# VectorE copies the second PSUM bank of the position product and its tail in each query tile's last quarter, ScalarE the first bank

### What is the reference?

```
q, k, v = heads(x @ Wq + bq), heads(x @ Wk + bk), heads(x @ Wv + bv)
p = (positional_encoding(S, D) @ Wpos).reshape(S, H, dh)
content_score = einsum('bshd,bthd->bhst', q + u_bias, k)
pos_score = rel_shift(einsum('bshd,thd->bhst', q + v_bias, p))
attn = softmax((content_score + pos_score) / sqrt(D))
ctx = einsum('bhst,bthd->bshd', attn, v)
```

### What does the change do?

In a tile's last quarter ScalarE copies only the first 512 columns of `g_ps`, and VectorE copies the other 512 (counted by the semaphore `rest_copied`) and the 128 of `tail_ps` (`tail_copied`). The three loops of waits follow: the write to `g_tab` waits for all three copies, the next position product into `g_ps` for the first two, the next one into `tail_ps` for the tail. In VectorE's order the two copies stand behind `add_max` and ahead of `take_output`, in the step that begins a tile.

```diff
         @block.sync: def write_g(n):
                 sp.wait_ge(g_copied, n + 1)
+                if c == QT - 1:
+                    sp.wait_ge(rest_copied, t + 1)
+                    sp.wait_ge(tail_copied, t + 1)
         @block.tensor: def place(n, low_rows):
                 if n >= 1 and not low_rows:
                     pe.wait_ge(g_copied, n)
+                    if c == 0:
+                        pe.wait_ge(rest_copied, t)
+                    if c == QT - 1 and t >= 1:
+                        pe.wait_ge(tail_copied, t)
         @block.vector
+            def copy_tail(n):
+                t = n // QT
+                dve.wait_ge(placed, n + 1)
+                if t >= 1:
+                    dve.wait_ge(g_out[QT - 1], 16 * t)
+                nc.vector.tensor_copy(g_sb[:, seq - 512:seq], g_ps[:, 512:CH]).then_inc(rest_copied, 1)
+                nc.vector.tensor_copy(g_sb[:, seq:W], tail_ps[:, 0:P]).then_inc(tail_copied, 1)
+
-            for n in range(1 - AHEAD, N + 2):
+            for n in range(1 - POS, N + 2):
                 if 0 <= n - 1 + AHEAD < N:
                     add_max(n - 1 + AHEAD)
+                if n - 1 + POS < N and (n - 1 + POS) % QT == QT - 1:
+                    copy_tail(n - 1 + POS)
                 if n >= 1 and n % QT == 0:
                     take_output(n // QT - 1)
         @block.scalar: def copy_g(n):
-                if c == QT - 1:
-                    nc.scalar.activation(g_sb[:, seq:W], tail_ps[:, 0:P], ACT.Copy)
-                nc.scalar.activation(g_sb[:, c * CH:(c + 1) * CH], g_ps[:], ACT.Copy).then_inc(g_copied, 1)
+                wide = CH if c < QT - 1 else 512
+                nc.scalar.activation(g_sb[:, c * CH:c * CH + wide], g_ps[:, 0:wide], ACT.Copy).then_inc(g_copied, 1)
```

More of the change, by code:

```diff
@@ L1812, in flash_phase @@
         pos_in = [m.sem(f"pos_in{s}") for s in range(RING)]
-        placed, g_copied = m.sem("placed"), m.sem("g_copied")
+        placed, g_copied, tail_copied = m.sem("placed"), m.sem("g_copied"), m.sem("tail_copied")
+        rest_copied = m.sem("rest_copied")
         scored, added, maxed, exped = m.sem("scored"), m.sem("added"), m.sem("maxed"), m.sem("exped")
```

### Where does the old version spend its time?

One profiled execution on the slowest core, in us unless ns is written; L12 is line 12 of the kernel. 1 busy time (PEld: TensorE's weight loads), 2 busy tenths in 40 slices (PEclk: granted clock), 3 DMA queues, 4 the chain that ended last, 5 costly groups with the idle time before them and its releaser, 6 DMA issues. The chain is left out here.

```text
span 5134.5 us, 117024 instructions
## 1 busy us (share of the span) xinstructions
PE 4725.1 (92%) x43920; PEld 3123.9 (61%) x43920; DVE 4026.6 (78%) x8394; ACT 4014.8 (78%) x4966; POOL 483.0 (9%) x424
## 2 busy tenths in 40 slices
PE   7899979586999999999999999999999999969993
PEld 4455556353666666666666666666666666647662
DVE  7699955494888888888888888888888888867665
ACT  3377744254999999999999999999999999954550
POOL 3200013251000000000000000000000000011110
PEclk9899989797999999999999999999999999989996
DMA  6688833378999999999999999999999999941101
GB/s 191 195 202 203 199 109 110 104 248 259 342 351 354 350 352 364 339 347 366 348 355 357 348 344 355 354 352 351 355 339 348 362 338 340 340 150 40 41 25 66
DMA packets 605430, 1398.29 MB, mean 272 GB/s; under 512 B 102656, under 2 KB 328576, under 8 KB 599872
## 3 DMA queue, kind: packets, MB, share of 16 engines
q1 hardware_dynamic: 594688, 1379.73, 78.3%
q0 software_dynamic: 8192, 8.40, 0.5%
q10 hardware_dynamic: 2112, 4.19, 0.3%
HBM read 741.94 MB, written 650.18 MB: 271 GB/s over the span
## 5 line engine op out<-in xcount | busy, mean ns | idle before, releaser
L2046 DVE TENSOR_TENSOR f_lo<-f_t_ps,f_hi 128x512 f16<-128x512 f32 x2048 | 1319.5, 686 | 361.9 <-ACT f_hi L2090 308.6
L2096 ACT ACTIVATE f_s<-f_s,f_neg_max 128x1024 f32<-128x1024 f32 x1024 | 1171.9, 1144 | 6.7 <-DVE f_neg_max L2039 6.6
L1988 PE MATMUL f_t_ps<-f_id,f_s 128*128 128x128 f32 x8192 | 1123.1, 280 | 9.4 <-DVE f_lo L2046 9.4
L2084 ACT ACTIVATE f_g<-f_g_ps 128x1024 f32<-128x1024 f32 x1024 | 1049.4, 1025 | 104.7 <-PE f_g_ps L1943 64.2
L1988 PEld LDWEIGHTS f_t_ps<-f_id,f_s 128*128 128x128 f32 x8192 | 874.9, 141 | 377.0 <-issue 293.3
L2090 ACT ACTIVATE f_hi<-f_t_ps 128x1024 f16<-128x1024 f32 x1024 | 1050.0, 1025 | 13.9 <-PE f_t_ps L1988 12.9
L2032 DVE CUSTOM_DVE_ANT_0 f_s<-f_s_ps,f_s,f_run_max 128x1024 f32<-128x1024 f32 x768 | 980.0, 1276 | 40.1 <-issue 25.5
L1936 PE MATMUL f_g_ps<-f_p,f_qv 128*128 128x512 f16 (+1 forms) x2240 | 618.1, 365 | 39.0 <-DMA f_qh<-q_tab 31.7
L2000 PE MATMUL f_o_ps<-f_v,f_hi 128*128 128x129 f16 x8192 | 650.9, 221 | 0.4 <-ACT f_hi L2090 0.4
L1970 PE MATMUL f_s_ps<-f_k,f_qc 128*128 128x512 f16 x2048 | 612.0, 380 | 33.5 <-DVE f_run_max L2032 32.7
L2000 PEld LDWEIGHTS f_o_ps<-f_v,f_hi 128*128 128x128 f16 x8192 | 563.5, 98 | 12.1 <-ACT f_hi L2090 0.5
(11 more groups left out here) (226 smaller groups left out, 6032.0 us busy)
## 6 DMA issues: line engine op xcount, KB each, us to landing
f_s<-g_tab SPq DMA_DIRECT2D x1024, 512.0 KB, 5.9
g_tab<-f_g SPq DMA_DIRECT2D x768, 512.0 KB, 4.7
g_tab<-f_g SPq DMA_DIRECT2D x256, 576.0 KB, 4.4
win_k<-qk_t SPq DMA_DIRECT2D x128, 256.0 KB, 4.1
win_v<-v_rows SPq DMA_DIRECT2D x64, 512.0 KB, 5.1
qk_t<-qkv_qk_o SPq DMA_DIRECT2D x32, 512.0 KB, 4.3
q_tab<-tab_qo SPq DMA_DIRECT2D x16, 1024.0 KB, 4.9
v_tab<-tab_vo SPq DMA_DIRECT2D x16, 516.0 KB, 3.7
```

Source lines behind the costliest of these rows:

```text
L1988: tr = nc.tensor.transpose(t_ps[:, k, :], s_sb[:, n % RING, k * P:(k + 1) * P], id_sb[:])
L2046: nc.vector.tensor_tensor(lo_sb[:, n % 2, ks], t_ps[:, ks], hi_sb[:, n % 2, ks], ALU.subtract).then_inc(lo_half, 1)
L2084: nc.scalar.activation(g_sb[:, c * CH:(c + 1) * CH], g_ps[:], ACT.Copy).then_inc(g_copied, 1)
L2096: nc.scalar.activation(s_sb[:, n % RING], s_sb[:, n % RING], ACT.Exp, bias=neg_max[:, t % 2:t % 2 + 1], scale=sc).then_inc(exped, 1)
```

### How long did it take before?

| | before |
|---|---|
| median of 3 runs | 5129.35 us |
| profiled execution, its time | 5136.31 us |
| profiled execution, its span | 5134.5 us |
| TensorE busy over the span | 4725.1 us (92%) |
| VectorE busy | 4026.6 us (78%) |
| ScalarE busy | 4014.8 us (78%) |
| granted clock of TensorE, mean | 0.969 |

### What did the forecast say?

TensorE was taken to bound the attention phase; its two delays, not adding up, were taken as 0.18 us per tile, 256 x 0.18 = 46 us, so 5129 + 46 = 5175 us, with a range of 5135 to 5250.

### What happened to the run time?

The edit cost 0.71% of the run time.

The changed kernel took 5166.35 us (median of 4 runs, 5158.98 to 5178.16), beside 5130.42 us (5128.23 to 5133.71) for the kernel before in the same comparison. The ratio is 1.0071 with a 95% interval of 1.0059 to 1.0083: 36 us slower, 30 to 43 us by the interval.

A forecast was written before the change was run, and what follows sets the result against it.

The forecast's parts named there:

- TensorE bounds the attention phase; nothing comes back for ScalarE's relief: Attention phase: TensorE busy 250.8 of 254 us, so the 640 columns per tile leaving ScalarE give nothing back.
- A read of 512 PSUM columns takes about 0.69 us, the tail about 0.29: VectorE's two new copies between add_max and take_output: about 0.69 us for 512 columns, 0.29 us for the tail's 128.
- The wait of the next position product for VectorE's copy costs 0.1 to 0.2 us: TensorE's next position product: second bank's copy ends near 3004.88, weights were loaded at 3004.69; new wait of 0.1 to 0.2 us.
- low_part starts late, add_max ends late, and the content product waits 0.18 us: VectorE after the copies: low_part starts about 3005.25 not 3005.07, add_max ends 3007.73 not 3007.55, content product 0.18 us late.
- The two delays of TensorE, by the wait and by the late low_part, don't add up: TensorE, already late by the position product's wait, finds the content product's delay nearly done; 0.18 us per tile in all.
- If the late write makes reads late for add_max, it is more, and that sets the upper bound: Last quarter's write to g_tab starts about 1 us later; reads late for add_max would cost more, up to 5250 us.

### Why was the prediction right in its direction and wrong in its parts?

The change made the kernel 36 us slower (5130.42 to 5166.35 us, ratio 1.0071, 1.0059 to 1.0083). The main cause is that VectorE's two copies, placed between `add_max` and `take_output`, end 0.08 us too late for TensorE in every tile: the regular tile grew from 12.71 to 12.79 us, which makes about 20 us. The other 16 us come from the last quarter's write to DRAM, which goes out 1 us later with a read behind it in SyncE's order, so that reads come late for `add_max` in more tiles. Put into the kernel before one at a time, VectorE's work cost 16 us and the late write 14, by the ratios.

**TensorE bounds the attention phase; nothing comes back for ScalarE's relief.** Right. ScalarE's busy time fell by 124 us (4014.8 to 3890.4), and its waits for the transposes rose from 12.9 to 122.0 us. With the tail's copy back on ScalarE, TensorE's new wait a bank later and the read ahead of the write, but ScalarE still free of 512 columns per tile, the kernel ran at 0.9999 of the time before (0.999 to 1.0009).

**A read of 512 PSUM columns takes about 0.69 us, the tail about 0.29.** Right: 687 and 281 ns, each close to its neighbour of the same width. The difference, 406 ns for 384 columns (512 less 128), is 1.06 ns per column. The Trainium skill, "VectorE: DVE Perf Modes", section "Why PSUM operands drop a tier", says that an fp32 operand in PSUM leaves VectorE only its basic rate. By that the trace agrees: the copy took as long as a subtraction with two inputs (687 and 685 ns).

**The wait of the next position product for VectorE's copy costs 0.1 to 0.2 us.** Right in kind, too large. Measured from the transposes, the weights were loaded 0.26 us later than before, but the matmul started only 0.07 us later (0.09 in the median of all tiles), since before the change the load began 0.22 us ahead of its matmul, and now 0.03. The Trainium skill, "TensorE: Matmul & The Clock Gate", section "Architectural detail: the array is 16× 32×32, not 1× 128×128", says that TensorE's queue can take weight loads ahead of running matmuls. By that the trace agrees: before the change the load began at 3004.69, while the content product's matmuls ran (0.59 us from 3004.48), and its own matmul at 3004.91. With the tail given back to ScalarE, so that only this wait was left, the regular tile still took 12.79 us.

**low_part starts late, add_max ends late, and the content product waits 0.18 us.** This is the step that failed, and it was the term of the sum: 0.18 us per tile, where the runs show 0.08. VectorE is indeed late, but `low_part` by 0.08 us relative to TensorE and not 0.18 (2.33 us behind the start of the transposes against 2.25). The two copies, `take_output` and `low_part` each began 0.08 to 0.09 us before the end of the one ahead, the first copy together with the last 0.08 us of `add_max`, so that `low_part` came at 2.33 us where the prediction had 2.43. Nor was the content product held up: in the next step it started 1.65 us behind the transposes before and after. In an undisturbed tile of the changed kernel the 0.08 us is lost at the position product, and TensorE does not wait for VectorE a second time. Without that wait the first to notice is not the content product but the transposes of the next step, which wait for the second half of `low_part` in their middle: 1.16 us and not 1.09. Additions of the same length on VectorE alone, with no new wait and no late write, gave 12.79 us per tile and 1.0032 of the time.

**The two delays of TensorE, by the wait and by the late low_part, don't add up.** Right, and shown from both sides. Moving the new wait of TensorE back by a bank won nothing (1.0073), as the transposes then paid the same time. With VectorE's tail copy gone, the wait at the position product paid it. Only with both eased was the tile back at 12.70 us.

**If the late write makes reads late for add_max, it is more, and that sets the upper bound.** Right as a mechanism, but kept out of the sum, and it is nearly half of the measured loss. The late write alone, put into the kernel before, cost 14 us (ratio 1.0027, 1.0018 to 1.0036). Issuing the read ahead of the write took the changed kernel from 1.0071 to 1.0032. That 5175 us came so near to 5166 was luck: one term was more than twice too large (46 us against 20) and another was left out (16 us).

What stays open: the part of the loads for the next head was read from the trace only; no kernel without those loads was run. Nor was the read put ahead of the write in the kernel before, so it is not shown how much of the 16 us comes from undoing the delay and how much from a read that is earlier than it ever was. That the late pair of transfers slows the reads issued behind it is read from their times to landing. And no run kept both copies whole and put them elsewhere in VectorE's order.

### What carries over to other kernels?

Before work moves to an engine with spare time, place the moved instruction on that engine's timeline and list everybody who waits for it and for what stands behind it in its order. Here VectorE idled 42 of 254 us, and still an insertion of 0.97 us was late for two customers, by less than 0.1 us each; where both are work of one engine, as here, take the larger of such delays, not their sum. And look at the queue that issues the transfers as at an engine: a write that waits holds up the read behind it, and with the DMA engines busy for 0.97 to 0.99 of the time, as here, this comes out as rare, long waits, for the reads issued next as well, that no single undisturbed step shows.

### What did the runs show that was not expected?

- A delay of 0.9 us in one of four writes per tile, with about 8 us between issuing a read and using it, costs 14 us over 256 tiles. In an undisturbed tile it costs nothing (12.72 against 12.71 us); it raised the disturbed tiles from 54 to 73. The waits grew for the reads issued after the one that was held up.
- Swapping the read and the write in SyncE's order for one step in four takes that cost off the changed kernel while the write stays late: 35 us of excess in disturbed tiles against 63.
- Transposes that wait in their middle show no idle time of their own in the rows: the weight-load group grows from 0.86 to 0.94 us and the matmul group from 1.09 to 1.16. The group's duration was the only sign.
